# A deformable convolution's loop with the second replication split in two, and a depthwise convolution shared by two engines

**Trace summary.** How to read it: one execution, slowest core, us unless ns; L and a number is a source line. 1 busy time by engine, 2 the same in 40 slices (tenths; PEclk the granted TensorE clock), 3 DMA queues, 4 the chain that set the end, 5 groups by cost and what they waited for, 6 DMA issues and landing times.

```text
span 357.2 us, 6436 instructions
## 1 busy us (share of the span) xinstructions
PE 319.0 (89%) x2428; PEld 216.6 (61%) x2428; DVE 231.5 (65%) x401; ACT 166.1 (47%) x332; POOL 139.2 (39%) x178
## 2 busy tenths in 40 slices
PE   7999588988989989888888879989989999999886
PEld 7477344334344443434334338778989999889876
DVE  3589477878778797887865663435756314364586
ACT  2353755756677575756667530014022302484410
POOL 3507567887648385584878832000000000000000
PEclk9999679999999999999999999999999998999999
DMA  5530200000100003940000004000000000000000
GB/s 177 199 51 0 88 32 1 32 29 2 52 2 29 32 0 86 135 55 0 3 1 2 0 2 168 2 0 1 2 0 4 2 0 2 1 2 0 2 1 29
DMA packets 23712, 10.93 MB, mean 31 GB/s; under 512 B 20930, under 2 KB 21954, under 8 KB 23426
## 3 DMA queue, kind: packets, MB, share of 16 engines
q1 hardware_dynamic: 23681, 10.53, 11.4%
HBM read 8.03 MB, written 2.49 MB: 29 GB/s over the span
## 4 chain that ended last, share of the span: by engine, by line
PE 58%; DVE 22%; ACT 9%; issue 7%; POOL 2%; DMA 1%; DVEq 0%; SPq 0%; ACTq 0%
PE PS L1226 10%; PE PS L1238 8%; PE PS L1451 8%; DVE prod L676 7%; PE PS L1210 4%; PE PS L1137 4%; PE PS L1311 3%; ACT rows L990 2%; PE PS L1159 2%; PE PS L1303 2%; PE PS L1254 2%; DVE mhat L669 2%; PE PS L1513 2%; PE PS L1550 2%; PE PS L1396 1%
## 5 line engine op out<-in xcount | busy, mean ns | idle before, releaser
L676 DVE SCALAR_TENSOR_TENSOR prod<-tent_x,PS 128x1024 f32<-128x1024 f32 (+1 forms) x80 | 87.7, 1105 | 4.0 <-PE PS L1226 3.3
L1003 ACT ACTIVATE tent_x<-PS 128x512 f32<-128x512 f32 (+1 forms) x80 | 44.3, 554 | 44.1 <-PE PS L1212 43.8
L487 POOL TENSOR_SCALAR tent_x<-tent_x 128x512 f32<-128x512 f32 (+1 forms) x80 | 45.8, 581 | 39.4 <-ACT tent_x L1003 37.7
L1226 PE MATMUL PS<-mhat_hi,img_hi 64*128 64x512 f32 (+1 forms) x160 | 40.2, 497 | 13.2 <-DVE prod L676 13.0
L491 POOL TENSOR_TENSOR mhat_lo<-mhat,mhat_hi 128x512 fp32r<-128x512 f32 (+1 forms) x40 | 47.9, 1198 | 4.9 <-ACT mhat_hi L1010 2.6
L1137 PE MATMUL PS<-idle 128*128 128x128 f32 x370 | 48.5, 287 | 1.0 <-POOL idle L458 1.0
L1137 PEld LDWEIGHTS PS<-idle 128*128 128x128 f32 x370 | 46.4, 202 | 3.3 <-issue 2.1
L669 DVE SCALAR_TENSOR_TENSOR mhat<-PS,above 128x512 f32<-128x512 f32 (+1 forms) x40 | 25.4, 635 | 27.8 <-PE PS L1212 27.1
L1238 PE MATMUL PS<-prod,deform 128*32 128x512 f32 (+1 forms) x320 | 39.2, 562 | 0.0
L1210 PE MATMUL PS<-rows,tables 56*128 56x512 bf16 (+1 forms) x80 | 30.2, 378 | 8.6 <-ACT rows L990 3.6
L1210 PEld LDWEIGHTS PS<-rows,tables 56*128 56x128 bf16 x80 | 7.5, 94 | 46.2 <-issue 26.1
(11 more groups left out here) (299 smaller groups left out, 543.9 us busy)
## 6 DMA issues: line engine op xcount, KB each, us to landing
taps<-taps_dram SPq DMA_DIRECT2D x16, 120.0 KB, 3.9
cblock<-cblock_dram SPq DMA_DIRECT2D x1, 1585.5 KB, 6.8
mix<-mix_dram SPq DMA_DIRECT2D x1, 1462.0 KB, 6.2
taps_dram<-taps_half SPq DMA_DIRECT2D x4, 256.0 KB, 2.1
taps_dram<-taps_half SPq DMA_DIRECT2D x4, 224.0 KB, 2.3
deform<-deform_dram SPq DMA_DIRECT2D x1, 788.5 KB, 7.2
img<-m_plus_dram SPq DMA_DIRECT2D x1, 512.0 KB
img<-m_minus_dram SPq DMA_DIRECT2D x1, 512.0 KB
```

Of the source, the lines that this page charges most:

```text
L487: nc.gpsimd.tensor_scalar(tent, tent, -1.0, 1.0, ALU.mult, ALU.add).then_inc(tent_ready, 1)
L676: V.scalar_tensor_tensor(prod[:, q % 2, 2 * k:2 * k + 2, 0:w], tent_x[:, q % NBUF, :, 0:w], 0.0, PS[:, SUM + 2 * k:SUM + 2 * k + 2, 0:w], ...
L1003: A.activation(tent_x[:, q % NBUF, half, 0:w], PS[:, REP_X, 0:w], ACT.Abs).then_inc(dist_x_ready, 1)
L1226: last = M.matmul(PS[:, SUM + 2 * k + half, 0:w], image[g, b, k, :], points[g, q % NBUF, 0:w], start=(i == 0), stop=(i == 2))
```

**Old kernel.**

| what | before |
|---|---|
| median of 3 runs | 357.53 us (357.40 to 358.34) |
| the profiled execution | 359.37 us, its span 357.2 us |
| busy in the span: PE, DVE, ACT, POOL | 319.0, 231.5, 166.1, 139.2 us |
| chain that ended last | PE 58%, DVE 22%, ACT 9%, issue 7% |
| from 0 to 45 us: PE, DVE, ACT, POOL busy | 37.41, 27.53, 20.54, 20.11 us, granted clock 0.92 |
| from 209.5 to 357 us, behind the loop | 147.5 us, PE busy 137.49 |
| DVE line 669, 512 columns, one | 0.69 us |
| DVE line 567, 4 columns, while POOL line 468 fills 3456 columns from 9.21 us for 3.00 us | 2.37 us |
| DVE cast of 432 columns, at 31.55 us (line 660) and at 148.87 us (line 717) | 0.79 and 0.39 us |
| PE lines 1210 and 1212 at 156.77 us, 512 columns each | both start at 156.77, 0.39 us each |
| last loads of taps (line 444) | 13 issues from 141.63 us take 12.22 us, 3.9 us to land |

**Computes.**

```
x_proj = x @ w_in + b_in                       # the image that is sampled
x1  = depthwise 3x3 conv(x, dw_w) + dw_b
x1  = gelu(layer_norm(x1) * ln_g + ln_b)
offset = x1 @ w_off + b_off
mask = softmax(x1 @ w_msk + b_msk, over the 9 points)
out = sum over the points of bilinear_sample(pad(x_proj), grid + offset) * mask
x   = x + (out @ w_out + b_out)
```

**Patch.** The second replication of a chunk is taken apart: the product for REP_M is issued ahead of `columns_sum`, the one for REP_X behind it, with a semaphore for each. Five of the nine depthwise taps go to VectorE, which adds them into one tile that TensorE then centres with one product. The filling of the gaps in `parts` goes from GpSimd to ScalarE, ahead of everything there. The fine parts of the images (`img_lo`) are made one ahead of `first_parts`, three behind it and four in the loop. Two of the three casts that split the points move in the loop from VectorE to ScalarE (from the third image on). Loads of ScalarE's function tables move ahead of their use, the `phi` loads, the batch-norm folding and `w_phi` move back, `taps` products move from chunks 5 to 21 to chunks 6 to 25, and there are fewer filler products (`keep_clock`).

```diff
--- before
+++ after
@@ names @@
+        PE_TAPS = 4
...
+        DW_ROWS = 2 * HP - 2
+        dw_part = ln_all[:, 2:4].rearrange("p a n -> p (a n)")[:, 0:DW_ROWS * W].rearrange("p (y x) -> p y x", x=W)
+        dw_part_2 = ln_all[:, 2:4].rearrange("p a n -> p (a n)")[:, 0:2 * HP * W].rearrange("p (b n) -> p b n", b=B2)[:, :, 0:T]
+
+        def tap_rows(p):
+            i, j = divmod(p, 3)
+            return xn_pad[:].rearrange("p b y x -> p (b y) x")[:, i:i + DW_ROWS, j:j + W]
@@ schedule @@
-        TAPS_AT = {b * NCH + k: (j,) for j, (b, k) in enumerate((b, k) for b in range(1, 5) for k in range(TURN_AT))}
+        TAPS_AT = {b * NCH + k: (j,) for j, (b, k) in
+                   enumerate((b, k) for b in range(1, 6) for k in range(TURN_AT) if 1 <= NCH * (b - 1) + k <= 20 and (b, k) != (5, 1))}
+        IMAGE_AT = {1: 4, 2: 5, 3: 6, 4: 7}
-        MIX_AT = (4, 7, 8, 9)
+        MIX_AT = (7, 8, 9, 10)
@@ sync: the six phi loads go behind the stores of xproj and the loads of img @@
-            sp.wait_ge(spec_loaded, 16)
-            at = SEGS[0] // 2
...
+            sp.wait_ge(spec_loaded, 16)
+            at = SEGS[0] // 2
...
@@ gpsimd @@
-            pool.wait_ge(xn_ready, B2)
...
-            nc.gpsimd.memset(gaps, 0.0).then_inc(gaps_zero, 1)
-            nc.gpsimd.memset(points[:, :, 3 * STRIP:LANES], 0.0).then_inc(gaps_zero, 1)
-            pool.wait_ge(gaps_zero, 2)
-            nc.gpsimd.memset(parts[:, :, :, :, ONE_ROW:ONE_ROW + 1], 1.0).then_inc(ones_set, 1)
...
-            for b in range(B):
+            def image_rest(b):
                 pool.wait_ge(img_hi_ready, b + 1)
                 nc.gpsimd.tensor_tensor(img_lo[:, b], img[:, b], img_hi[:, b].bitcast(F32), ALU.subtract).then_inc(img_lo_ready, 1)
+
+            image_rest(0)
+            pool.wait_ge(first_parts, 1)
+            for b in range(1, 4):
+                image_rest(b)
...
+                if q in IMAGE_AT:
+                    image_rest(IMAGE_AT[q])
...
@@ vector, ahead of the loop @@
-            V.tensor_tensor(dw_taps, e_("centre").unsqueeze(1).broadcast_to([P, NP, P]),
-                            e_("dw_w").unsqueeze(2).broadcast_to([P, NP, P]), ALU.mult).then_inc(dw_taps_ready, 1)
+            V.tensor_tensor(dw_taps[:, 0:PE_TAPS], e_("centre").unsqueeze(1).broadcast_to([P, PE_TAPS, P]),
+                            e_("dw_w")[:, 0:PE_TAPS].unsqueeze(2).broadcast_to([P, PE_TAPS, P]), ALU.mult).then_inc(dw_taps_ready, 1)
...
             V.tensor_scalar(w_soft[:], w_soft[:], w_max[:], None, ALU.subtract).then_inc(w_logit, 1)
...
+            step(V.tensor_scalar(dw_part, tap_rows(PE_TAPS), e_("dw_w")[:, PE_TAPS:PE_TAPS + 1], None, ALU.mult))
+            for p in range(PE_TAPS + 1, NP):
+                last = V.scalar_tensor_tensor(dw_part, tap_rows(p), e_("dw_w")[:, p:p + 1], dw_part, ALU.mult, ALU.add)
+                if p < NP - 1:
+                    step(last)
+            last.then_inc(dw_part_ready, 1)
...
@@ vector: the five steps on bn_s and bn_b become fold_norms(), called with the w_phi step behind the last add_bias @@
...
@@ vector, in the loop @@
             def tent_y(q):
                 w = CHUNKS[chunks[q][1]][1]
-                dve.wait_ge(rep_ready, 2 * q + 2)
+                dve.wait_ge(rep_m_ready, 2 * q + 2)
                 dve.wait_ge(above_ready, q + 1)
...
-                    V.tensor_copy(hi, src).then_inc(high_parts, 1)
-                if q in MID_AT:
-                    u = MID_AT[q]
+                    if u == 1:
+                        V.tensor_copy(hi, src).then_inc(high_parts, 1)
+                if MID_AT.get(q) == 1:
+                    u = 1
...
@@ scalar @@
+            act.wait_ge(idle_set, 1)
+            A.activation(unread[:, 0:1], idle[:, 0:1], ACT.Sqrt)
...
+            A.activation(gaps, idle[:, 0:1].unsqueeze(1).unsqueeze(3).broadcast_to([P, na, 3, STRIP - 3 * G]),
+                         ACT.Copy, scale=0.0).then_inc(gaps_zero, 1)
+            A.activation(points[:, :, 3 * STRIP:LANES], idle[:, 0:1].unsqueeze(1).broadcast_to([P, na, LANES - 3 * STRIP]),
+                         ACT.Copy, scale=0.0).then_inc(gaps_zero, 1)
+            act.wait_ge(gaps_zero, 2)
+            A.activation(points[:, :, ONE_ROW], idle[:, 0:1].broadcast_to([P, na]), ACT.Copy).then_inc(ones_set, 1)
...
             def tent_parts(q):
                 w = CHUNKS[chunks[q][1]][1]
-                act.wait_ge(rep_ready, 2 * q + 1)
+                act.wait_ge(rep_m_ready, 2 * q + 1)
...
+                    if HIGH_AT.get(q - 1, 0) > 1:
+                        u = HIGH_AT[q - 1]
+                        src, hi, mid, lo = points_of(u)
+                        act.wait_ge(weighted_ready, u - 1)
+                        A.activation(hi, src, ACT.Copy).then_inc(high_parts, 1)
+                    if HIGH_AT.get(q - 2, 0) > 1:
+                        u = HIGH_AT[q - 2]
+                        src, hi, mid, lo = points_of(u)
+                        act.wait_ge(rest_ready, u)
+                        A.activation(mid, left_of(u), ACT.Copy).then_inc(mid_parts, 1)
...
@@ tensor @@
-            keep_clock(14)
...
+            keep_clock(6)
             pe.wait_ge(xn_ready, B2)
...
-            for p in range(NP):
-                i, j = divmod(p, 3)
-                last = M.matmul(PS[:, 3, :], dw_taps[:, p], xn_pad[:, :, i:i + H, j:j + W], start=(p == 0), stop=(p == NP - 1))
-            last.then_inc(centre_ps, 1)
+            for p in range(PE_TAPS):
+                M.matmul(PS[:, 3, :], dw_taps[:, p], tap_input(p), start=(p == 0), stop=False)
+            keep_clock(1)
+            pe.wait_ge(dw_part_ready, 1)
+            M.matmul(PS[:, 3, :], e_("centre"), dw_part_2, start=False, stop=True).then_inc(centre_ps, 1)
...
-            def replicate(q, second):
+            def replicate(q, second, which=(0, 1)):
                 b, k = chunks[q]
                 o, w = CHUNKS[k]
                 if second:
-                    pe.wait_ge(above_ready, q + 1)
-                    pe.wait_ge(dist_x_ready, 2 * q + 1)
+                    if 0 in which:
+                        pe.wait_ge(above_ready, q + 1)
+                    if 1 in which:
+                        pe.wait_ge(dist_x_ready, 2 * q + 1)
...
-            keep_clock(20, TR)
+            keep_clock(7, TR)
...
                 rows_sum(q, 1)
+                if q + AHEAD < len(chunks):
+                    replicate(q + AHEAD, 1, (0,))
                 if q >= 1:
                     columns_sum(q - 1)
                 if b and k == TURN_AT:
                     project(b - 1)
                 if q + AHEAD < len(chunks):
-                    replicate(q + AHEAD, 1)
+                    replicate(q + AHEAD, 1, (1,))
```

More of the change, by code:

```diff
@@ L308, in conv_attn_hybrid @@
             sem("std_ready"), sem("rstd_ready"), sem("rstd_ps"), sem("normed"), sem("gelu_ready"))
+        dw_part_ready = sem("dw_part_ready")
         mxy_ps, mxy_ready, logit_ready, exp_ready = (
             sem("mxy_ps"), sem("mxy_ready"), sem("logit_ready"), sem("exp_ready"))
+        weighted_ready = sem("weighted_ready")
         first_parts, high_parts, rest_ready, mid_parts, low_parts = (
@@ L313, in conv_attn_hybrid @@
         rows_ps, rows_ready = sem("rows_ps"), sem("rows_ready")
+        rep_m_ready = sem("rep_m_ready")
         rep_ready, above_ready, dist_x_ready, tent_ready = (
@@ L427, in _ @@
                 sp.dma_start(dst, src).then_inc(img_loaded, 16)
+            sp.wait_ge(spec_loaded, 16)
+            at = SEGS[0] // 2
+            for slot in range(1, NI):
+                n = SEGS[slot] // 2
+                for par in range(2):
+                    cols = slice(SPEC["phi"].start + par * HALF_ROWS + at, SPEC["phi"].start + par * HALF_ROWS + at + n)
+                    src = spec_in[slot * 32:(slot + 1) * 32, cols].unsqueeze(0).broadcast_to([slot, 32, n])
+                    sp.dma_start(spec[0:slot * 32, cols], src).then_inc(phi_loaded, 16)
+                at += n
             sp.wait_ge(img_lo_ready, B)
@@ L492, in _ @@
                                         ALU.subtract).then_inc(mhat_lo_ready, 1)
-                if q - AHEAD in HIGH_AT:
-                    u = HIGH_AT[q - AHEAD]
+                if q in IMAGE_AT:
+                    image_rest(IMAGE_AT[q])
+                if HIGH_AT.get(q - AHEAD) == 1 or HIGH_AT.get(q - AHEAD - 1, 0) > 1:
+                    u = HIGH_AT.get(q - AHEAD - 1) or 1
                     src, hi, mid, lo = points_of(u)
@@ L502, in _ @@
                     nc.gpsimd.tensor_tensor(left_of(u), src, hi, ALU.subtract).then_inc(rest_ready, 1)
-                if q - AHEAD in MID_AT:
-                    u = MID_AT[q - AHEAD]
+                if MID_AT.get(q - AHEAD) == 1 or MID_AT.get(q - AHEAD - 1, 0) > 1:
+                    u = 1 if MID_AT.get(q - AHEAD) == 1 else MID_AT[q - AHEAD - 1]
                     src, hi, mid, lo = points_of(u)
@@ L562, in _ @@
```

(62 more changed lines are left out.)

13 lines of the change are left out of this document (4 added, 9 removed).

**Effect.** Change in run time: +1.9%.

The changed kernel took 364.36 us in the median of 4 runs (362.83 to 366.96), against 357.93 us before (357.40 to 358.59, 4 runs). The ratio is 1.0186, 95% interval [1.0119, 1.0254]: it is slower by about 1.9%. One execution of the kernel with both parts undone, 359.03 us, was in a slow state: it is left out of that kernel's ratio, but not of its median (353.96 us, 353.62 without it). The profiled execution took 362.83 us, its span 360.7 us.

What follows compares the result with a forecast made beforehand. The prediction took a serial prelude to about 41 us and a loop paced by a 4.2 us ring as the bounds: 357.5 - 10 (loop) - 6 (prelude) + 1 (late taps loads) = 342.5 us, range 336 to 349.5.

Steps and rivals of the forecast that it cites:

- the ring: Loop: VectorE multiplies, TensorE sums rows and columns and replicates, VectorE makes mhat; 4.2 us a chunk, forecast 3.2.
- TensorE's work takes over at about 3.4 us a chunk: Loop: PE's own work becomes the limit, about 3.2 us plus 0.2 a chunk, plus transposes, projection and taps.
- the 20 forecast: Loop: estimated 20 us an image in place of 21.3, so 10 us gained over eight images.
- The 4.2 us: Loop before the change: time a chunk of the ring through VectorE and TensorE, taken as the loop's pace.
- The halves that no longer run side by side: Loop: the two halves of the split second replication run apart, costing PE 0.2 us a chunk.
- VectorE loses two casts an image: Loop: two casts an image, about 1.2 us, leave DVE and ScalarE takes them.
- The prelude gives 6 us: Serial chain before the loop, to about 41 us: taps 3.7, splitting of first points about 2, batch-norm steps 0.3 us.
- the forecast 3.7 us: Prelude: four taps on PE beside a five-tap DVE sum end at 14.6 in place of 18.3 us.
- the forecast 2: Prelude: with GpSimd held back, five steps splitting the first points give about 2 us; cast 0.79 against 0.39 us.
- A microsecond for the late taps loads: Loop: 1 us charged against the gains because taps loads land about when chunk 30 wants them.
- the strongest way to the other side: Split replication, ScalarE's casts, 4 us taps stalls and TensorE's lost clock eat the gains: 360 us; slower 0.03.

Runs made afterwards that it cites:

- the kernel with both parts undone: The changed kernel with the second replication joined behind the column sum and the two ScalarE casts back on VectorE: 353.96 us, ratio 0.9877.

**Why the prediction was wrong.**

The prediction was 342.5 us, range 336 to 349.5, with 0.95 for faster; the kernel took 364.36 us against 357.93, slower by 1.9%.

**The main cause is the split of the second replication.** Its product for REP_M makes the rows from which VectorE makes mhat, that for REP_X the columns from which ScalarE makes its second `tent_x`. With the two products joined again behind the column sum and all else of the change kept, the kernel took 354.64 us, 9.7 us less. The split alone, put into the kernel before, took 363.08 us, 1.39% slower than before. Before, the column sum (0.99 us) needed nothing of ScalarE's current work: one started at 169.37 us while `above` ran to 169.70 and the first `tent_x` from 169.59 to 170.19, so ScalarE's time was hidden. The split puts the rows for mhat ahead of the column sum, and they need `above`. TensorE works through its products in order, so the column sum stands still behind that wait (12.9 us in 22 waits from 60 to 205 us, none before, in place of 10.2 us for VectorE's multiplication), and the columns for the tent come behind the column sum, so ScalarE's second `tent_x` waits 44.2 us in that stretch in place of 35.8. The steps that overlapped are now in series: `above` 0.6, rows 0.39, column sum 0.99, columns 0.33, `tent_x` 0.5, `mhat_hi` 0.6, 3.4 us in all, and then whatever ScalarE has in that chunk. The Trainium skill, "PSUM — Partial Sum Buffer", section "Engine vs sequencer instructions", says that matmuls start and complete in program order. The trace agrees: in each of the 15 chunks from 124 to 187 us of the changed kernel the column sum starts 0.21 to 0.32 us behind the start of the rows for mhat that had waited, never ahead of it.

Point by point:

1. *"With the rows for mhat ahead of the column sum, 0.99 us leaves the ring, which would then close in 3.2 us", and TensorE's work takes over at about 3.4 us a chunk.* This is the step that failed. The 0.99 us did leave VectorE's ring: TensorE's wait for its multiplication, 10.2 us from 60 to 205 us, went, and VectorE's chain share fell from 22 to 14%. But they entered the ring through ScalarE, that is the round of steps that wait for each other from one `above` to the next, which I had not closed. Its pieces took 3.7 us at the least and 4.1 us and more where ScalarE had a cast or a copy to make, and of the five steps from column sum to column sum in an image four became longer than before (as 3.77 to 4.39 us), so an image took 22.49 us, not the 20 forecast and not the 21.34 of before. The 4.2 us were also those of one chunk: three of the five steps in an image had taken 3.77 to 3.98 us before, so TensorE's busy time of 18.8 us an image left little to free in them. The gain was booked too high for any ring: what the split could free was TensorE's wait of 10.2 us for VectorE, and it made TensorE's busy time between the first and the last projection 4.9 us longer (from 120.0 to 124.9 us; 6.3 us when put alone into the kernel before), which by this estimate leaves some 5 us where the forecast had 9 for that stretch, even had no new wait come.

2. *The halves that no longer run side by side cost TensorE 0.2 us a chunk.* The amount was right in size, the place was not thought of. The changed kernel's TensorE is busy 19.7 us an image and 18.8 with the replication joined, 0.2 us a chunk. An extra pair of products in each chunk, put into the row sum of the joined kernel, raised it to 19.45 us an image and cost 2.2 us (356.87 against 354.64). Letting one half wait for the other behind the column sum, 0.44 us a chunk, raised it to 20.4 us an image and cost 8.0 us (362.64). What delays ScalarE's second `tent_x` costs more than what merely keeps TensorE busy.

3. *VectorE loses two casts an image, which ScalarE takes*: counted as relief. The casts had taken 0.39 and 0.82 us on VectorE, as forecast, but VectorE's busy time between the first and the last projection hardly fell (105.6 to 105.2 us), because one multiplication an image grew from 0.31 to 1.26 us beside GpSimd's `mhat_lo`. With the replication split, putting them back on VectorE gave 4.0 us (364.36 to 360.37); with it joined, 0.7 us (354.64 to 353.96), which is within the spread. So they made the loss larger where the split had put ScalarE on the ring: each stands there with 0.56 us, as at 176.11 us in the chain.

4. *The prelude gives 6 us.* The mechanism was right, the size too large: the first row sum started 4.7 us earlier. The shared depthwise sum ended at 14.96 us in place of 18.3, 3.3 of the forecast 3.7 us; the five steps on the first points gave 1.5 us of the forecast 2, as one cast, beside GpSimd's first image, took 0.89 us, no less than before. The batch-norm and `w_phi` steps, which the change moves back, came to stand on VectorE from 32.32 to 34.06 us, right ahead of the first mhat. It ended at 34.67 us, and the product that waits for it started at 34.77 after TensorE had stood still for 0.60 us. Of the 4.7 us only 1.4 were left by the first projection. With the split and the moved casts both undone the rest of the change took 353.96 us, 1.23% less than before, and its gain at the first projection was 2.9 us, at the last 3.05. So the steady images neither gave nor took there.

5. *A microsecond for the late taps loads.* In the joined kernel ScalarE waited 0.4 us for them, though the chain there runs through these loads from 153 to 174 us; in the changed kernel no such wait stands in the chain from 150 to 222 us.

The forecast of the strongest way to the other side had named the delay by ScalarE's casts and the lost side-by-side running and gave 360 us, but with a chance of 0.03; it missed the wait for `above`.

TensorE projects once for each image. Between the start of its first and of its last projection the kernels compare so, in the profiled executions:

| kernel | from the first to the last projection, us | TensorE busy in it, us |
|---|---|---|
| before | 136.44 | 118.87 |
| before, with the split alone | 140.36 | 125.16 |
| changed | 143.35 | 124.92 |
| changed, both products behind the column sum | 136.78 | 120.02 |
| the same with an extra pair in each row sum | 137.83 | 124.16 |
| the same, one product waiting for the other | 142.34 | 129.59 |
| changed, both products ahead of the column sum | 145.44 | 119.30 |

The last row is the plainest: TensorE was busy no longer than with the products joined behind, and the stretch took 8.7 us more, all of it standing still.

What stays open: how the split's loss divides between TensorE standing still and the 0.3 to 0.4 us by which the columns come later for the halves' sake. With both halves ahead of the column sum, side by side, TensorE stood 18.6 us and the kernel took 362.47 us; with both behind it, one after the other, 362.64 us. Each is by itself enough for most of the loss, and they don't add up; the second also keeps TensorE busy 9.6 us longer, so for it lateness and TensorE's time are not told apart. A kernel that moved ScalarE's `mhat_hi` out of the ring (364.72 us) doesn't decide it, as it gained 0.67 us an image and lost 5.0 us up to the first projection, where its granted clock was lower too.

**What to carry to other kernels.**

Before moving an instruction forward in an in-order queue, ask what it waits for and what other engines did meanwhile: the work that now stands behind the wait was hiding that engine's time. When one ring closes at 4.2 us, list the other rings through the same instructions with their new order, ScalarE's here, before the gain is booked; a busy share of 47% said nothing of it. Of a wait that goes, book no more than TensorE's idle time ahead of it, less the busy time that the new order adds (10.2 and 4.9 us here). Two small products that run side by side are best kept together, and an engine's time is cheap or dear by who waits behind it.

**What the runs showed of the hardware that was not expected.**

- A VectorE operation on 4 columns took 2.37 us beside GpSimd's 3.00 us fill of 3456 bf16 columns, and 0.23 us once ScalarE made the fill (3.08 us there). The Trainium skill, "SBUF — State Buffer", section "Who interferes with whom", describes an exclusive lock on the ports that VectorE and GpSimd share. The trace agrees with it in that the short operation ended when the fill did (12.23 and 12.21 us). Two VectorE operations on 4 columns just ahead of it ran beside the same fill in 0.17 and 0.16 us.
- A VectorE multiplication of two operands of 144 columns took 1.26 us on average from 60 to 205 us in the changed kernel, and 0.31 us before. At 128.00 us it ran beside GpSimd's `mhat_lo` (127.71 to 129.09 us) and ended at 129.25; before, at 127.22 us, GpSimd did nothing beside it.
- TensorE's granted clock was at half (1.2 GHz) from 34 to 42 us in the changed kernel; in the 4 us ahead of this TensorE was busy 2.07 us, at 0.80 on average. In the kernel before it was 0.53 and 0.50 from 38 to 46 us and 0.69 to 50 us, with 1.53 us of busy time from 34 to 38 us. In the changed kernel it fell a second time, to 0.64 on average from 50 to 54 us, behind 4 us in which TensorE was busy 2.51 us; in the kernel before, 4 us with 2.67 us of busy time (50 to 54 us) were followed by the full clock. The starts of the loop in the two kernels differ by this too, and no run took it apart.
